# Attention scores by four 32-row groups of the array instead of block-diagonal queries

### Which function is being tuned?

```python
q = query @ Wq + bq                       # query: layernorm(x), (16, 64, 128)
kv = context @ Wkv + bkv                  # context: (16, 64, 128)
scores = jnp.einsum('bhid,bhjd->bhij', q, k) * scale          # h: 16 heads, d: 8
scores = jnp.where(mask[:, None, None, :], -jnp.inf, scores)
attn = jax.nn.softmax(scores, axis=-1)
out = jnp.einsum('bhij,bhjd->bhid', attn, v)
...
x = x + jnp.tanh(g_xattn[0]) * (out @ Wout + bout)
x = x + jnp.tanh(g_ffn[0]) * moe_top2(layernorm(x))           # 8 experts, hidden 512
```

### What does the change do?

- The score matmul no longer works on all 128 rows. Four heads (32 features) form a row group. For each item of a pair and each row group one matmul takes the plain queries of the item as stationary operand (32 rows by 64 columns of the array) and gives 256 columns: four heads of 64 keys. The keys are masked within the group only, so `kbd` has 4 copies and not 8; `qbd` and `ks` are gone.
- The two buffers of scores become one of four half-filled banks, worked in two halves (f = 0, 1) by PE and DVE, with one semaphore step for each half.
- The penalty comes from four mask rows (partitions 0, 32, 64, 96) that a DMA writes and POOL scales, over all 128 partitions; a row of ones is its stationary operand.
- Keys and queries are projected in two halves of the batch; the second half is spread after the scores of pair 0. The head mask is a reduction of the identity on DVE. POOL no longer spreads keys.
- In the loop the scores of pair p+1 stand after the projection of p-3 and around the values of p-2, and the filler matmuls at the end of the loop are dropped.

The core of the diff:

```diff
-            kbd = early("kbd", [P, HH, 2 * NP * T])
-            qbd = early("qbd", [P, 2, NP, 2, T])
-            ks = early("ks", [P, 2 * NP * T])
+            kbd = early("kbd", [P, QH, NP * P])
+            qs = early("qs", [P, NP * P])
             cT = early("cT", [C, NP * P])
+            mask_u8 = early("mask_u8", [P, B, T], U8)
+            penalty = early("penalty", [P, B, T], BF16)
...
-        pS = [ps(f"pS{r}", [128, 1024]) for r in range(2)]
+        pS_all = ps("pS", [128, 2048])
+        pS = [pS_all[:, 1024 * r:1024 * r + 1024] for r in range(2)]
+        pS_v = pS_all[:, :].rearrange("p (r u g j) -> p r u g j", r=4, u=2, g=QH)[:, :, 0]
...
+            sp.dma_start(b_rows[72:73, :], row(bq)).then_inc(ld_bias, 16)
+            sp.dma_start(b_rows[73:75, :], bkv.rearrange("(f c) -> f c", f=2)).then_inc(ld_bias, 16)
...
-            then(g.memset(hmask[:, :], 1.0))
-            for a in range(2):
-                part = hmask[64 * a:64 * a + 64, :]
-                then(g.affine_select(out=part, in_=part, compare_op=ALU.is_ge, fill=0.0, base=0,
-                                     pattern=[[-D, HH]], channel_multiplier=1))
-                then(g.affine_select(out=part, in_=part, compare_op=ALU.is_ge, fill=0.0, base=D - 1,
-                                     pattern=[[D, HH]], channel_multiplier=-1))
-            g.memset(mhalf[:, :], -0.5).then_inc(c_head, 1)
+            g.memset(mask_u8[:, :, :].bitcast(U32), 0).then_inc(c_mask, 1)
+            g.memset(ones_row[:, :], 1.0).then_inc(c_pair, 1)
+            g.memset(mhalf[:, :], -0.5).then_inc(c_half, 1)
+            pool.wait_ge(c_half, 1)
...
+            pool.wait_ge(ld_pen, 16)
+            g.tensor_scalar(penalty[:, :, :], mask_u8[:, :, :], MASKED, None, ALU.mult).then_inc(pen_ready, 1)
...
-            pool.wait_ge(k_ready, 2)
-            for h in range(0, 4):
-                g.tensor_scalar(kbd_v[:, h, :, 1, :], ks_v[:, :, 1, :], hmask[:, h:h + 1], None, ALU.mult
-                                ).then_inc(kbd_ready_pool, 1)
...
+            def keys(h):
+
+                if h == 0:
+                    pe.wait_ge(ld_wkv, 16)
+                else:
+                    pe.wait_ge(kbd_ready_dve, QH)
+                    pe.wait_ge(kbd_ready_act, QH)
+                pe.wait_ge(cT_ready, h + 1)
+                for u, bank in ((0, p6), (1, p7)):
+                    at = 512 * h + 256 * u
+                    mm(bank[:, 0:256], wkv_sb[:, 0:C], cT[:, at:at + 256], start=True, stop=True).then_inc(k_ps, 1)
+
+            def queries(h):
+
+                pe.wait_ge(ld_wq, 16)
+                pe.wait_ge(xT_ready, h + 1)
+                mm((BANKS[2], pT2[:, 512:1024])[h], wq_sb[:, :], xnT[:, 512 * h:512 * h + 512], start=True, stop=True
+                   ).then_inc(q_ps, 1)
+
+            def scores(p, f):
+
+                if p >= 1:
+                    pe.wait_ge(shifted, 2 * (p - 1) + f + 1)
+                if p == XH:
+
+                    pe.wait_ge(qs_ready, 2)
+                    pe.wait_ge(kbd_ready_act, 2 * QH)
+                    pe.wait_ge(kbd_ready_dve, 2 * QH)
                 for a in range(2):
-                    last = mm(BANKS[2 + f][64 * a:64 * a + 64, :], wkv_sb[:, HALF * f:HALF * f + HALF],
-                              cTv[:, a], start=True, stop=True, tile_position=(0, 64 * a))
-                last.then_inc(k_ps, 1)
-
+                    for r in (2 * f, 2 * f + 1):
+                        q = slice(32 * r, 32 * r + 32)
+                        mm(pS_v[64 * a:64 * a + 64, r], ones_row[q, :],
+                           penalty[q, 2 * p + a, :].unsqueeze(1).broadcast_to([32, QH, T]),
+                           start=True, stop=False, tile_position=(32 * r, 64 * a))
+                for a in range(2):
+                    for r in (2 * f, 2 * f + 1):
+                        q = slice(32 * r, 32 * r + 32)
+                        at = (2 * p + a) * T
+                        last = mm(pS_v[64 * a:64 * a + 64, r], qs[q, at:at + T], kbd[q, :, at:at + T],
+                                  start=False, stop=True, tile_position=(32 * r, 64 * a))
+                last.then_inc(s_ps, 1)
+
+            keys(0)
             turn_x(0)
-            keys(0)
+            pe.wait_ge(ld_bias, 16 * 5)
+            nc.tensor.transpose(BANKS[0][:, 0:75], b_rows[:, :], ident[0:75, 0:75]).then_inc(bT_ps, 1)
+            queries(0)
...
-            for f in range(2):
-                for a in range(2):
-                    last = mm((p6, p7)[f][64 * a:64 * a + 64, :], wq_sb[:, HALF * f:HALF * f + HALF],
-                              xTv[:, a], start=True, stop=True, tile_position=(0, 64 * a))
-                last.then_inc(q_ps, 1)
-
-            kv = kbd[:, :, :].rearrange("p h (f n j) -> p f n h j", f=2, n=NP)
-
-            def scores(p, f):
-
-
-                if p >= 2 and f == 0:
-                    pe.wait_ge(shifted, p - 1)
-                if p == NP // 2 and f == 0:
-
-                    pe.wait_ge(qbd_ready_dve, 4)
-                    pe.wait_ge(qbd_ready_act, 4)
-                    pe.wait_ge(kbd_ready_act, 7)
-                    pe.wait_ge(kbd_ready_pool, 4)
-                bank = pS[p % 2][:, 512 * f:512 * f + 512]
-                mm(bank, batch_row[:, :], penalty[:, p, :].unsqueeze(1).broadcast_to([64, HH, T]),
-                   start=True, stop=False)
-                last = mm(bank, qbd[:, f, p, :, :].rearrange("p a i -> p (a i)"), kv[:, f, p],
-                          start=False, stop=True)
-                if f == 1:
-                    last.then_inc(s_ps, 1)
...
-            pe.wait_ge(qbd_ready_act, 2)
-            pe.wait_ge(kbd_ready_act, 3)
-            pe.wait_ge(kbd_ready_dve, 5)
+            pe.wait_ge(qs_ready, 1)
+            pe.wait_ge(kbd_ready_act, QH)
+            pe.wait_ge(kbd_ready_dve, QH)
             scores(0, 0)
             scores(0, 1)
+            keys(1)
+            values(0)
+            queries(1)
             scores(1, 0)
             scores(1, 1)
+            pe.wait_ge(qs_ready, 2)
             values(1)
 
-            pe.wait_ge(qbd_ready_act, 4)
+            pe.wait_ge(kbd_ready_act, 2 * QH)
             pe.wait_ge(bvm_ready, 1)
             pe.wait_ge(ld_wout, 16)
...
-                if p >= NP - 1:
-
-                    pe.wait_ge(shifted, NP - 1)
-                    keep_busy(BANKS[1], 2)
-                if 1 <= p < NP - 1:
-                    scores(p + 1, 0)
                 if p >= 1:
                     transpose_probs(p - 1)
                 if p >= 5:
                     turn_x2(p - 5)
-                if 1 <= p < NP - 1:
-                    scores(p + 1, 1)
                 if p >= 6:
                     logits(p - 6)
                 if p >= 3:
                     if p == 3:
                         pe.wait_ge(bias_y_ready, 1)
                     project(p - 3)
-                if p == NP:
-                    keep_busy(BANKS[1], 2)
+                if 1 <= p < NP - 1:
+                    scores(p + 1, 0)
                 if p >= 2:
                     weighted_values(p - 2)
+                if 1 <= p < NP - 1:
+                    scores(p + 1, 1)
...
+            def keys_in(h):
+
+                act.wait_ge(k_ps, 2 * h + 2)
+                at = 512 * h + 256
+                for g in range(QH):
+                    sc.activation(kbd[:, g, at:at + 256], p7[:, 0:256], ACT.Identity, bias=bkm[:, g:g + 1],
+                                  scale=hmask[:, g:g + 1]).then_inc(kbd_ready_act, 1)
+
+            act.wait_ge(bkm_ready, 1)
+            keys_in(0)
...
+            dve.wait_ge(c_ident, 1)
+            v.tensor_reduce(hmask[:, :], ident[:, :].rearrange("p (r g d) -> p g r d", r=4, g=QH), AX_XY, ALU.add
+                            ).then_inc(hmask_ready, 1)
...
+            def keys_in(h):
+
+                dve.wait_ge(k_ps, 2 * h + 1)
+                for g in range(QH):
+                    v.tensor_scalar(kbd[:, g, 512 * h:512 * h + 256], p6[:, 0:256], bk_sb, hmask[:, g:g + 1], ALU.add, ALU.mult
+                                    ).then_inc(kbd_ready_dve, 1)
+
+            def queries_in(h):
+
+                dve.wait_ge(q_ps, h + 1)
+                v.tensor_scalar(qs[:, 512 * h:512 * h + 512], (BANKS[2], pT2[:, 512:1024])[h], bq_sb, SCALE, ALU.add,
+                                ALU.mult).then_inc(qs_ready, 1)
+
             dve.wait_ge(bT_ready, 1)
-            v.tensor_scalar(bqs[:, :], bq_sb, SCALE, None, ALU.mult).then_inc(bqs_ready, 1)
-            dve.wait_ge(k_ps, 2)
-            v.tensor_scalar(ks[:, 512:1024], BANKS[3], bk_sb[:, 1:2], None, ALU.add).then_inc(k_ready, 1)
-            dve.wait_ge(c_head, 1)
-            dve.wait_ge(k_ready, 2)
...
-                dve.wait_ge(s_ps, p + 1)
-                sv = pS[p % 2][:, :].rearrange("p (h j) -> p h j", h=H)
-                then(v.tensor_reduce(negmax[:, p, :], sv, AX_X, ALU.max, negate=True))
-                if p >= 2:
```

(156 more changed lines are left out.)

1 line of the change is left out of this document (removed).

### What did one profiled run look like?

How to read it: one execution, slowest core, us unless ns; L and a number is a source line. 1 busy time by engine, 2 the same in 40 slices (tenths; PEclk the granted TensorE clock), 3 DMA queues, 4 the chain that set the end, 5 groups by cost and what they waited for, 6 DMA issues and landing times.

```text
span 143.7 us, 2931 instructions
## 1 busy us (share of the span) xinstructions
PE 128.2 (89%) x1095; PEld 95.7 (67%) x1095; DVE 92.2 (64%) x212; ACT 78.5 (55%) x166; POOL 66.8 (47%) x90
## 2 busy tenths in 40 slices
PE   5867769999999999889689999999999999999780
PEld 5634312464565656768577888889888899899370
DVE  5587992656489988977889559734566543353232
ACT  1413960288473766589427855776545454645510
POOL 6593898049003744769740855999930000000000
PEclk9999965899999999999977999999999999999997
DMA  3922999980000000000000000000000000000005
GB/s 98 270 46 89 361 349 348 350 259 5 5 2 0 0 7 0 5 0 5 0 5 0 0 0 2 0 0 5 0 0 0 0 5 0 2 0 0 0 5 146
DMA packets 12092, 8.50 MB, mean 59 GB/s; under 512 B 2277, under 2 KB 10030, under 8 KB 12078
## 3 DMA queue, kind: packets, MB, share of 16 engines
q1 hardware_dynamic: 10734, 7.59, 17.2%
q10 hardware_dynamic: 1344, 0.72, 1.9%
HBM read 7.78 MB, written 0.52 MB: 58 GB/s over the span
## 4 chain that ended last, share of the span: by engine, by line
PE 74%; DVE 13%; DMA 3%; ACT 3%; issue 3%; POOL 1%; SPq 0%; DVEq 0%
PE pS L573 13%; PE pT L790 12%; PE pS L762 6%; PE pS L764 6%; PE pS L763 6%; PE pT L588 4%; PE pS L571 4%; PE p L834 4%; DMA x_sb<-in_x_dram 3%; PE pT L506 3%; PE p L609 2%; PE p L615 2%; PE pT L805 2%; DVE kbd L1097 2%; DVE xn L1079 2%
## 5 line engine op out<-in xcount | busy, mean ns | idle before, releaser
L1253 DVE SCALAR_TENSOR_TENSOR hg<-pS,bT,hs 128x304 f32<-128x304 f32 x32 | 17.1, 533 | 23.6 <-ACT hs L1014 23.5
L1014 ACT ACTIVATE hs<-pS,bT 128x304 f32<-128x304 f32 x32 | 16.5, 515 | 22.4 <-PE pS L764 22.2
L790 PE MATMUL pT<-z,wp_sb 128*128 128x304 f32 x64 | 21.9, 425 | 0.7 <-ACT z L1020 0.4
L573 PE MATMUL pS<-kbd,qbd 128*128 128x512 f32 x32 | 20.5, 726 | 0.0
L763 PE MATMUL pS<-xe_hi,w_lo 128*128 128x304 f32 x64 | 19.3, 302 | 0.0
L1020 ACT ACTIVATE z<-hg 128x304 f32<-128x304 f32 x32 | 14.3, 448 | 0.3 <-DVE hg L1253 0.3
L923 ACT ACTIVATE pm<-pm 128x1024 f32<-128x1024 f32 x8 | 8.5, 1057 | 11.0 <-DVE pm L1123 10.9
L1120 DVE TENSOR_REDUCE negmax<-pS 128x16 f32<-128x1024 f32 x8 | 9.7, 1218 | 6.3 <-PE pS L573 6.3
L763 PEld LDWEIGHTS pS<-xe_hi,w_lo 128*128 128x128 f32 x64 | 12.1, 189 | 1.1
L762 PE MATMUL pS<-xe_hi,w_hi_first 128*128 128x304 f32 x32 | 12.5, 389 | 0.3 <-DVE hg L1253 0.3
L936 ACT ACTIVATE pT<-pT 128x512 f32<-128x512 f32 x16 | 8.7, 594 | 6.6 <-PE pT L588 6.6
(11 more groups left out here) (194 smaller groups left out, 284.5 us busy)
## 6 DMA issues: line engine op xcount, KB each, us to landing
w_raw<-in_L_ffn_w_c_fc_dram SPq DMA_DIRECT2D x8, 256.0 KB, 6.5
w_raw<-in_L_ffn_w_gate_dram SPq DMA_DIRECT2D x8, 256.0 KB, 6.3
wp_sb<-in_L_ffn_w_c_proj_dram SPq DMA_DIRECT2D x8, 256.0 KB, 7.0
c_sb<-in_ctx_dram ACTq DMA_DIRECT2D x2, 256.0 KB, 4.9
x_sb<-in_x_dram SPq DMA_DIRECT2D x2, 256.0 KB, 4.4
out_dram<-c_sb SPq DMA_DIRECT2D x1, 256.0 KB, 2.4
out_dram<-c_sb SPq DMA_DIRECT2D x2, 128.0 KB, 2.2
wkv_sb<-in_L_xattn_Wkv_dram ACTq DMA_DIRECT2D x1, 128.0 KB, 5.4
```

What stands on the lines that cost most here:

```text
L573: last = mm(bank, qbd[:, f, p, :, :].rearrange("p a i -> p (a i)"), kv[:, f, p], start=False, stop=True)
L790: last = mm(pT2[:, 0:ES], wp_sb[:, e, c, :], z[:, m % 3, :], start=(c == 0), stop=(c == FC - 1))
L1014: sc.activation(hs[:, m % 2, :], pS[m % 2][:, 0:ES], ACT.Identity, bias=bfc_sb[:, e, c:c + 1]).then_inc(h_ready, 1)
L1253: v.scalar_tensor_tensor(out=hg[:, m % 2, :], in0=pS[m % 2][:, 512:512 + ES], scalar=bg_sb[:, e, c:c + 1], in1=hs[:, m % 2, :], op0=ALU.ad ...
```

### What were the times without the change?

| what | before |
|---|---|
| median time of 3 runs | 146.74 us (143.48 to 146.94) |
| time of the profiled execution | 145.48 us |
| span of the profiled execution | 143.7 us |
| busy, share of the span: PE / DVE / ACT / POOL | 89% / 64% / 55% / 47% |
| first score matmul starts | 19.3 us |
| first row maximum of the last pair (pair 7) starts | 58.92 us |
| first matmul of the experts (`up`) starts | about 82 us |

### What happened to the run time?

Change in run time: -6.3%.

| | before | after |
|---|---|---|
| median of 10 runs | 146.05 us (143.34 to 147.13) | 135.41 us (134.26 to 137.97) |
| ratio, with 95% interval | | 0.937 (0.930 to 0.944) |
| span of the profiled execution | 143.7 us | 132.2 us |

The kernel is 6.3% faster by the ratio, which leaves disturbed executions out and so is not the quotient of the medians. By the ratio that is 9.2 us of 146.05; the medians differ by 10.6 us, and the spans of the two profiled executions by 11.5 us. The trace lets us follow the gain with one landmark per pair: the start of the pair's first row maximum (`negmax`) on DVE, read from DVE's timeline.

A forecast was written before the change was run, and what follows sets the result against it. TensorE paced the old loop and DVE would limit the new one, with the gain ahead of the loop. Pair 7's maximum at 51.3 instead of 58.92 us, less 1.5 us for stalls, left about 6 us: 146.74 to 140.5 us, range 136 to 147.

The forecast's parts named there:

- The start of the first scores: Prologue: with fewer key and query copies on DVE, scores could start at 14.1 us instead of 19.3 us.
- The clock in the old kernel: Stretch before the loop: the prediction noted PE at 0.62 of its clock, with no gain claimed from it.
- The sum to pair 7: Prologue and loop: summing DVE's work, pair 7's maximum would start at 51.3 us instead of 58.92 us.
- 1.5 us for stalls: Given back from the gain for stalls of the single scores buffer and exponentials, leaving about 6 us.
- Row groups side by side: Attention loop: a half's four small matmuls overlap, so a pair's scores and penalty fall from 2.7 to 1.1 us.
- The rival that they would run one after the other: Attention loop: no overlap, scores 4.3 us and PE 6.4 us a pair, 152 us; chance of slower 0.12.
- The steady loop gains almost nothing: Attention loop: DVE becomes the limit at about 4.8 us a pair, against 4.86 us before.
- DVE's floor at 4.8 us per pair: Attention loop: DVE's operations of a pair, 4.51 us, come to about 4.8 us with two extra instructions.
- The clock as a risk: TensorE: a lower granted clock from a less busy PE would cost part of the gain; no size given.

### Why the prediction came out as it did

I forecast 140.5 us (136 to 147), faster; the kernel took 135.41 us at the median. Direction and place were right, and the size was too small: 6.2 us forecast, 10.6 us measured between the medians and 9.2 us by the ratio.

**The cause, as measured.** The row maximum of the last pair (pair 7) came 11.66 us earlier. 7.83 us of that were there by pair 1, and 3.83 us came between pair 1 and pair 7. The main cause is the prologue: DVE prepares the operands with less work and sooner, TensorE's clock no longer falls to half ahead of the first scores (it idles 1.47 us there, before 2.24), and DVE can start on half a pair's scores. Cheaper score matmuls are a third. The runs show it so:

- *Price of the scores, 4.0 us.* When the changed kernel issued its score matmuls twice, pairs 0 and 1 moved by 0.35 and 0.36 us only and pair 7 by 3.98 us. Pairs 1 to 7 took 30.69 us, as in the old kernel (30.90) and not 27.07, and the median rose by 3.4 us.
- *Clock, 3.1 us.* In the old kernel it is 8.71 us from the start of the first scores to pair 1's maximum, with TensorE at half clock. With filler matmuls in the idle time the clock stayed at 1.00 and it was 5.60 us; with the keys of one head only to spread it stayed at 1.00 too, and it was 5.59 us. The score matmuls had their old form in both. In this second kernel pair 7 came 4.93 us earlier.
- *Preparation, 2.9 us.* With the whole batch prepared ahead of the first scores, the changed kernel starts them at 17.46 instead of 19.31 us (1.85 us). The split of the batch into two halves brings pair 1 another 1.05 us.
- *The remaining 1.8 us up to pair 1.* With the whole batch prepared first it is 3.78 us from the scores' start to pair 1's maximum, against 5.60 us in the old kernel at full clock. The price is 0.36 us of it by the kernel with scores issued twice. The other 1.5 us I put down to DVE starting on half a pair's scores, which no run tried alone.

These are differences between single profiled executions, and like instructions of the prologue start up to some 0.2 us apart in them.

**The start of the first scores: right in number, and partly by luck.** I said that they could start at 14.1 us, when DVE is done with fewer copies; they start at 14.12 us. The steps to it were off: the normalisation ended at 10.98 and not 11.6 us, DVE's first keys took 1.89 and not 1.4 us, DVE was done at 13.58 us, and the scores then waited for ScalarE's share of the keys until 13.87 us. Nor is this start what paces the next stage: DVE has other work of its own up to the first maximum at 15.07 us and no wait from 10.90 us to pair 1's maximum. The sum of DVE's work was the right thing to add up.

**The clock in the old kernel: not in the forecast as a gain.** The old kernel's granted clock was 0.62 from 19 to 28 us. I had read that as a risk for the changed kernel and not as a cost that the old one paid, 3.1 us.

**The sum to pair 7: a wrong count.** The term that was mis-sized is "pair 7's maximum would start at 51.3 us"; it started at 47.26 us. The prediction does not print the terms. In my working they were 15.6 us for pair 0, 4.8 us to pair 1, 2.8 to pair 2, 3.85 to pair 3, and then five pairs of 4.85 us. From pair 3 to pair 7 there are four. With four the sum is 46.45 us, 0.8 us short of the measured one. The trace has 15.07, 5.12, 4.10, 4.50 and four times 4.62 us. That this comes close is in part errors that cancel: the start and the loop were set too long, by 0.5 and 0.9 us. The steps to pairs 2 and 3 were set too short, and DVE's waits in them, 1.18 and 0.56 us, are what I gave back as 1.5 us for stalls. The slip of one pair, 4.85 us, is nearly the whole distance between forecast and medians.

**Row groups side by side: right.** Sixteen score instructions of 374 ns took 0.67 us together. The rival that they would run one after the other, for 152 us, did not come about. The price of a pair's scores and penalty on TensorE was 1.39 us where I had said 1.1. My sum left the penalty out: at the old kernel's 1.05 and 0.32 us for 512 columns, the 2,048 columns of a pair come to an estimated 5.5 us one after the other (I had 4.3) and 1.4 us by fours. DVE was the limit by then, so the difference cost nothing.

**"The steady loop gains almost nothing": half right.** I set DVE's floor at 4.8 us per pair; it is 4.62, against 4.86 before. From pair 3 to pair 7 the gain is 1.4 us (19.90 to 18.47). Between pairs 1 and 3 it is 2.4 us (11.00 to 8.60): there DVE waited 2.44 and 2.19 us for TensorE in the old kernel, and with the scores issued twice these two pairs take 10.61 us again. When the old kernel's penalty matmuls were left out, its pair fell to 4.36 us: DVE's floor without the halves. The halves so cost 0.26 us per pair. VectorE: DVE Perf Modes, of the Trainium skill, gives (N + 151)/0.96 ns for a float32 add under its section on the TRN2 errata. Estimated from that page, two of 512 cost 157 ns more than one of 1,024. The traces agree for these adds, which read PSUM, with 2 x 692 against 1,225 ns, 159 ns more.

**The clock as a risk: wrong in its reason.** I took a lower busy share of TensorE for a danger. In the changed kernel it was busy 6.70 of 9 us from 19 to 28 us and the clock was 1.00. In the old one the fall came with an unbroken idle time, from 17.07 to 19.31 us. When the changed kernel was made to start late, TensorE idled for 5.39 us, the clock fell to 0.50, and 3.66 us of delay became 5.86 us at pair 7.

**What stays open.** POOL's part in the preparation and the moved order of work in the loop were not tried alone. Nor does the record show where the profiled gain of 11.5 us loses the 2.3 us by which the ratio is smaller.

### What carries over to other kernels?

Follow one landmark per iteration through both traces and say how much of a gain is made before the loop, in it and after it; then count the iterations once more. When an engine's price falls, look for the next engine's floor: here 0.6 us less on TensorE took the old loop's pair from 4.86 to 4.36 us, and there DVE was busy 7.76 of 8 us. A low granted clock in the old profile can be a cost that a shorter wait gives back (3.1 us here), and a longer wait can bring it on: 3.7 us of delay became 5.9 us.

### What did the runs show of the hardware?

- Four row-and-column groups of 32 x 64 worked at once: eight float32 instructions of 374 ns in 0.60 us in the loop, where the full-height form needed 1.12 us for the same 512 score columns.
- Full clock in the early stage did not all reach the end. With fillers there, pair 7 came 2.67 us earlier, but from there to the end took 1.5 us longer, with the clock at 0.86 instead of 0.93 in the stage behind it. Over all eight profiled executions this last part goes with the granted clock from 60 to 80 us: 84.5 to 84.8 us where it was 1.00 (three), 84.8 and 84.9 where it was 0.91 (the kernels before and after), 85.9 to 86.5 where it was 0.83 (three). What sets the clock there was not tried.
- With the whole batch prepared first, TensorE waited 1.67 us ahead of the first scores at 17.46 us and the clock stayed at 1.00; the wait of 2.24 us in the kernel before was followed by 0.50. These are single cases, not a rule.
